# Experts of a vision tower: the router of the next image as units between chunks, expert weights spread by DMA onto the tokens of the third product

## The edit

`experts` is written anew. It loses its loops: a list of events (`experts_timeline`) gives the order, and each engine takes the events that are its own. The router of image b+1 is cut into units (`router_slots`) and these are placed between the chunks of image b's first five blocks; the router of image 0 comes first, alone. The third product, the second multiplication on VectorE and the split of the weights in three bfloat16 parts are gone. In their place the weights of an image are transposed, stored to DRAM, and loaded for each block with a partition broadcast into 64 partitions x 8 experts x 512 tokens; GpSimd multiplies the tokens with them into `fe`, and the second up product reads `fe` of its expert instead of `f`. Each expert is padded from 170 to 192 units, which makes 12 chunks; in every third chunk, where two experts meet, both up products are made in two halves of 64 units. The silu warm-up is gone, and the output is stored by SyncE.

```diff
+def router_slots(b):
+    slots = [[("load", b)], [], [], [("rms", b, 0)], [("scale", b, 0), ("rms", b, 1)]]
+    for j in range(UPS):
+        slots.append([("xt", b, j)] + [("scale", b, j + 1)] * (j + 1 < UPS))
+        slots.append([("logits", b, j)] + [("rms", b, j + 2)] * (j + 2 < UPS))
+    return slots + [[("most", b)], [], [("pick", b, 0)], [("pick", b, 1)], [("pick", b, 2)], [("wt", b)], [("base", b)], []]
...
+    for b in range(B):
+        beside, taken = (router_slots(b + 1) if b + 1 < B else []), 0
+        of = (BLOCKS - 2) * M_CHUNKS
+        for q in range(BLOCKS):
+            nb = b * BLOCKS + q
+            for k in range(M_CHUNKS):
+                if k == 0 and nb + 1 < B * BLOCKS:
+                    events.append(("spread", nb + 1))
+                if k == 4 and nb + 1 < B * BLOCKS:
+                    events.append(("scaled", nb + 1))
+                events.append(("up", nb, k))
+                at = q * M_CHUNKS + k + 1
+                while taken < min(at * len(beside) // of, len(beside)):
+                    events += beside[taken]
+                    taken += 1
+                events += late(nb * M_CHUNKS + k)
...
+                def spread(nb):
+                    b, q = divmod(nb, BLOCKS)
+                    sp.wait_ge(share_stored, START + 32 * (b + 1))
+                    if nb > 1:
+                        sp.wait_ge(fe_ready, START + nb - 1)
+                    rows = shares[b][:, q * QW:q * QW + width_of(nb)]
+                    sp.dma_start(spread_[nb % 2][C:P, :, 0:width_of(nb)], rows.partition_broadcast(C)).then_inc(spread_loaded[nb % 2], 16)
...
+                def scaled(nb):
+                    b, q = divmod(nb, BLOCKS)
+                    width = width_of(nb)
+                    pool.wait_ge(side_out, START + out_of("xt", b, q))
+                    if nb > 1:
+                        pool.wait_ge(up_ready, START + CHUNKS * (nb - 1))
+                    pool.wait_ge(spread_loaded[nb % 2], START + 16 * (nb // 2 + 1))
+                    whole = f[b % 2][C:P, q * QW:q * QW + width].unsqueeze(1).to_broadcast([C, E, width])
+                    pw.tensor_tensor(fe[nb % 2][C:P, :, 0:width], spread_[nb % 2][C:P, :, 0:width], whole, ALU.mult).then_inc(fe_ready, 1)
...
-                            v.tensor_tensor(product[u][:, 0:width], gate[u][:, 0:width], ps_b[u][:, 0:width],
-                                            ALU.mult).then_inc(product_ready, 1)
...
-                            v.tensor_tensor(hid[k % RH][:, 0:width], product[u][:, 0:width], ps_w[u][:, 0:width],
-                                            ALU.mult).then_inc(hid_ready, 1)
...
+                    v.tensor_tensor(hid[n % RH][:, 0:width], gate[u][:, 0:width], ps_b[u][:, 0:width], ALU.mult).then_inc(hid_ready, 1)
...
-                            nc.tensor.matmul(ps_w[u][:, 0:width], sel_b[:, units], weight_t[:, cols], start=True, stop=True).then_inc(up_ready, 1)
...
+                def up(nb, k):
+                    (b, q), width, n = divmod(nb, BLOCKS), width_of(nb), CHUNKS * nb + k
+                    u, cols = n % 2, slice(q * QW, q * QW + width)
+                    if k == 0:
+                        pe.wait_ge(fe_ready, START + nb + 1)
+                    if n >= 2:
+                        pe.wait_ge(hid_ready, START + n - 1)
+                    pe.sem_inc(taken, 1)
+                    parts = 2 if k % 3 == 1 else 1
+                    size = P // parts
+                    for h in range(parts):
+                        to, units = slice(size * h, size * (h + 1)), slice(k * P + size * h, k * P + size * (h + 1))
+                        e = (k * P + size * h) * E // HIDDEN
+                        mm.matmul(ps_a[u][to, 0:width], w_all[0:C, units], f[b % 2][0:C, cols], start=True, stop=True)
+                        ins = mm.matmul(ps_b[u][to, 0:width], w_all[C:P, units], fe[nb % 2][C:P, e, 0:width], start=True, stop=True)
+                    ins.then_inc(up_ready, 1)
```

More of the change, by code:

```diff
@@ L1913, in _ @@
                         does[kind](*which)
[L1916 to L1931, removed]
+M_CHUNKS = 12
@@ new lines, with experts_timeline, late @@
+M_LAG = 3
+M_BANKED = ("xt", "logits", "wt")
+def router_slots(b):
[4 more added lines that the diff above has]
+    return slots + [[("most", b)], [], [("pick", b, 0)], [("pick", b, 1)], [("pick", b, 2)], [("wt", b)], [("base", b)], []]
+def experts_timeline():
+    events = []
+    for slot in router_slots(0):
+        events += slot
+    events += [("spread", 0), ("scaled", 0)]
+    total = B * BLOCKS * M_CHUNKS
+    def late(n):
+        m, k = n - M_LAG, n % M_CHUNKS
+        nb = n // M_CHUNKS - 1
+        got = []
+        if k == 3 and nb >= 0:
+            got.append(("turn_sums", nb))
+        if m >= 0 and m % 2 == 0 and m < total:
+            got.append(("down", m))
+        if k == 1 and nb >= 0:
+            got.append(("copy", nb))
+        if k == 5 and nb >= 0:
+            got.append(("add", nb))
+            if nb % BLOCKS == BLOCKS - 1:
+                got.append(("store", nb // BLOCKS))
+        return got
+    for b in range(B):
[14 more added lines that the diff above has]
+                events += late(nb * M_CHUNKS + k)
+        assert taken == len(beside)
+    for n in range(total, total + 6):
+        events += late(n)
+    return events
@@ L1935, in experts @@
+def experts(nc, x2, base, out, shares, w_up, w_down, w_router, norm_col, rank_in, ident_in):
     tag = "moe"
     E = w_router.shape[1]
-    HIDDEN = w_1.shape[1]
+    HIDDEN = w_up.shape[1]
     CHUNKS = HIDDEN // P
-    LAG = 3
-    BLOCKS = QBLOCKS + 1
+    assert CHUNKS == M_CHUNKS and E * 3 == 2 * CHUNKS
+    timeline = experts_timeline()
+    number = {}
+    for e in timeline:
+        if e[0] in M_BANKED:
+            number[e] = len(number)
     with ExitStack() as ctx:
@@ L1943, in experts @@
         sb = lambda name, shape, dt=F32: sb_(f"{tag}_{name}", shape, dt)
+        both = lambda name, shape, dt=F32: [sb(f"{name}{u}", shape, dt) for u in range(2)]
         ps = lambda name, shape: ps_(f"{tag}_{name}", shape)
@@ L1946, in experts @@
         ident = sb("ident", [P, P])
-        ident_b = sb("ident_b", [P, P], BF16)
-        w_whole = [sb(f"w_whole{n}", [P, HIDDEN]) for n in range(2)]
+        w_all = sb("w_all", [P, HIDDEN])
         w2 = sb("w2", [P, CHUNKS, C])
[L1950 to L1954, removed]
+        wr, ncol, rank = sb("wr", [C, E]), sb("ncol", [P, 1]), sb("rank", [P, E])
+        half = sb("half", [P, UP])
         x = sb("x", [P, TILES, C])
-        acc = sb("acc", [P, TILES, C])
-        sq = sb("sq", [P, TILES, C])
+        acc = both("acc", [P, TILES, C])
+        sq = sb("sq", [P, UP, C])
         var, rstd = sb("var", [P, TILES]), sb("rstd", [P, TILES])
[L1960 to L1964, removed]
+        xs = both("xs", [P, UP, 2, C])
+        f = both("f", [P, SEQP])
+        logit, prob = sb("logit", [P, TILES, E]), sb("prob", [P, TILES, E])
         most, total = sb("most", [P, TILES]), sb("total", [P, TILES])
@@ L1967, in experts @@
         is_first, is_second, work = (sb(n, [P, TILES, E]) for n in ("is_first", "is_second", "work"))
-        gate = [sb(f"gate{n}", [P, QW]) for n in range(2)]
-        product = [sb(f"product{n}", [P, QW]) for n in range(2)]
-        RH = 5
+        share = sb("share", [P, E * TILES])
+        share_t = sb("share_t", [P, 2, P])
+        spread_ = both("spread", [P, E, QW])
+        fe = both("fe", [P, E, QW])
+        gate = both("gate", [P, QW])
+        RH = 6
         hid = [sb(f"hid{n}", [P, QW]) for n in range(RH)]
@@ L1974, in experts @@
         ps_b = [ps(f"ps_b{n}", [P, 512]) for n in range(2)]
-        ps_w = [ps(f"ps_w{n}", [P, 512]) for n in range(2)]
+        side = [ps(f"side{n}", [P, 512]) for n in range(2)]
         ps_o, ps_t = ps("ps_o", [P, 512]), ps("ps_t", [P, 512])
[L1977 to L1981, removed]
@@ L1987, in experts @@
+        spread_loaded = [sem(f"spread_loaded{u}") for u in range(2)]
         tile_view = lambda a, b: a[b].rearrange("(t p) c -> p t c", p=P)
-        tables = ((ident[:, :], ident_in), (w_whole[0][:, :], w_1), (w_whole[1][:, :], w_3), (w2[:, :, :], w_2),
-                  (sel[:, :], selector), (wr[:, :], w_router), (ncol[:, :], norm_col), (rank[:, :], rank_in))
+        tables = ((ident[:, :], ident_in), (w_all[:, :], w_up), (w2[:, :, :], w_down), (wr[:, :], w_router), (ncol[0:C, :], norm_col),
+                  (ncol[C:P, :], norm_col), (rank[:, :], rank_in))
@@ L1990, in experts @@
         CONSTS = 16 * len(tables)
[L1992 to L2003, removed]
+        ROWS_T = E * TILES - P
@@ L2005, in experts, with bank, room, out_of @@
+        width_of = lambda nb: QW if nb % BLOCKS < QBLOCKS else P
+        def bank(u):
+            return side[u % 2][:, :]
+        def room(u):
+            return max(u - 1, 0)
+        def out_of(*event):
+            return number[event] + 1
         begin()
@@ new lines, in store @@
```

(142 more changed lines are left out.)

227 lines of the change are left out of this document (55 added, 172 removed).

## The computation

```python
flat = _rmsnorm(x, ln2_w).reshape(-1, Cx)
probs = jax.nn.softmax(flat @ router_w.T, axis=-1)
tp, ti = jax.lax.top_k(probs, TOPK)
tp = tp / (jnp.sum(tp, axis=-1, keepdims=True) + 1e-09)
weights = jnp.sum(tp[..., None] * jax.nn.one_hot(ti, NE, dtype=flat.dtype), axis=1)
out = jnp.zeros_like(flat)
for e in range(NE):
    hh = jax.nn.silu(flat @ w1[e].T) * (flat @ w3[e].T)
    out = out + weights[:, e:e + 1] * (hh @ w2[e].T)
return x + out.reshape(Bx, Tx, Cx)
```

## The kernel as it stood

| what | value |
|---|---|
| time, median of 3 (lowest to highest) | 15184.48 us (15180.42 to 15188.07) |
| the profiled execution: time, span | 15180.49 us, 15178.4 us |
| mean granted TensorE clock of the span | 0.935 |
| share of the span: PE, ACT, DVE, POOL | 86%, 75%, 42%, 6% |
| logits, PE busy, all 8 images (L2137, 400 instructions) | 93.1 us |
| transposes of the tokens, PE busy, all 8 images (L2127, 104 and 96 instructions) | 28.6 us and 25.4 us |
| transposes of the output sums, PE busy (L2166, 200 instructions) | 34.8 us |
| DMA issue of moe_x, 800 KB | 5.4 us to landing |

### Its profile

The page is one execution under the profiler, slowest core; times in us unless marked ns, Lnnn a source line. Parts: engine busy times, 40 slices in busy tenths (PEclk is TensorE's granted clock), DMA queues, the critical chain, the costliest instruction groups (busy, mean ns, idle before and its releaser), DMA issues. The chain is left out here.

```text
span 15178.4 us, 277018 instructions
## 1 busy us (share of the span) xinstructions
PE 13022.5 (86%) x106548; PEld 4487.7 (30%) x106722; DVE 6332.0 (42%) x15439; ACT 11346.1 (75%) x14144; POOL 980.1 (6%) x1070
## 2 busy tenths in 40 slices
PE   5689989989998998999899899988776989887778
PEld 3432222323222332323233232321112333332222
DVE  5554443434344343334343333421004455436666
ACT  0078888898888889898988989899994666642222
POOL 1110000000000000000000000000001000000000
PEclk7699999999999999999999999999997898888888
DMA  0000000000000000000000000000000000010000
GB/s 17 14 8 9 10 9 9 5 12 9 8 5 13 7 7 12 8 8 6 13 8 7 12 8 8 7 8 5 1 1 11 16 12 16 12 23 13 13 13 6
DMA packets 519226, 148.13 MB, mean 10 GB/s; under 512 B 513939, under 2 KB 517566, under 8 KB 517974
## 3 DMA queue, kind: packets, MB, share of 16 engines
q1 hardware_dynamic: 492646, 124.36, 3.8%
q10 hardware_dynamic: 25328, 6.43, 0.2%
HBM read 71.92 MB, written 59.04 MB: 9 GB/s over the span
## 5 line engine op out<-in xcount | busy, mean ns | idle before, releaser
L1278 ACT ACTIVATE probs<-ring 128x898 f32<-128x898 f32 (+1 forms) x11200 | 9326.8, 942 | 1038.6 <-PE ring L1229 1013.8
L1213 PE MATMUL acc<-probs,v 128*5 128x449 f32 x44800 | 5353.1, 546 | 753.3 <-ACT probs L1278 678.0
L1229 PE MATMUL ring<-qt,kt 32*128 32x449 bf16 (+1 forms) x22400 | 2259.9, 362 | 155.7 <-ACT probs L1278 147.4
L1229 PEld LDWEIGHTS ring<-qt,kt 32*128 32x128 bf16 (+1 forms) x22400 | 635.9, 91 | 4549.0 <-ACT probs L1278 3733.6
L1908 ACT ACTIVATE ca_probs<-ca_ring 128x1024 f32<-128x1024 f32 (+4 forms) x1744 | 1267.2, 781 | 586.5 <-PE ca_ring L1853 402.1
L1213 PEld LDWEIGHTS acc<-probs,v 128*5 128x5 f32 x44800 | 709.7, 85 | 2175.4 <-issue 2109.5
L2218 ACT ACTIVATE moe_gate<-moe_ps_a 128x512 f32<-128x512 f32 (+1 forms) x616 | 339.9, 552 | 922.3 <-PE moe_ps_w L2179 922.3
L1875 PE MATMUL ca_acc<-ca_probs,ca_v 128*17 128x512 f32 (+4 forms) x6976 | 739.0, 499 | 29.5 <-issue 27.9
L1853 PE MATMUL ca_ring<-ca_qkt 128*128 128x512 bf16 (+4 forms) x3315 | 725.2, 332 | 35.6 <-ACT ca_probs L1908 18.5
L613 POOL TENSOR_TENSOR arena<-arena,hm 128x392 f32<-128x392 f32 x512 | 438.6, 887 | 4354.1 <-DVE arena L708 4311.8
L2178 PE MATMUL moe_ps_a<-moe_f,moe_w_whole 64*128 64x512 f32 (+1 forms) x1232 | 661.6, 618 | 29.5 <-DVE moe_hid L2109 23.5
(11 more groups left out here) (355 smaller groups left out, 12380.9 us busy)
## 6 DMA issues: line engine op xcount, KB each, us to landing
ca_x<-seq SPq DMA_DIRECT2D x16, 800.0 KB, 5.5
w_x<-tokens SPq DMA_DIRECT2D x512, 12.2 KB
tokens<-arena SPq DMA_DIRECT2D x512, 12.2 KB
w_x<-padded SPq DMA_DIRECT2D x512, 12.2 KB
padded<-arena SPq DMA_DIRECT2D x512, 12.2 KB
x<-seq SPq DMA_DIRECT2D x8, 800.0 KB, 5.4
moe_x<-x SPq DMA_DIRECT2D x8, 800.0 KB, 5.4
moe_acc<-base SPq DMA_DIRECT2D x8, 800.0 KB, 5.4
```

Of the source, the lines that this page charges most:

```text
L1213: ins = mm.matmul(acc[32 * h:32 * h + D + 1, 0:WIDTHS[qb]], v[b % 2][0:keys_of(t), t, 4 * hg + h, :], probs[0:keys_of(t), h % 2, 0:WIDTHS[ ...
L1229: ins = mm.matmul(ring[0:keys_of(t), n % RING, h % 2, 0:WIDTHS[qb]], kt[s % 2][rows, t * P:t * P + keys_of(t)], qt[s % 2][rows, qb * WIDE: ...
L1278: sc.activation(pb[n % PROBS][0:keys_of(t), :, 0:width], ring[0:keys_of(t), n % RING, :, 0:width], ACT.Exp).then_inc(exp_done, 1)
```

## Measured

Run time went down by 2.3%.

| kernel | median | lowest to highest | runs |
|---|---|---|---|
| before | 15182.45 us | 15180.33 to 15188.07 | 4 |
| after | 14835.73 us | 14829.94 to 14838.61 | 4 |

The ratio is 0.9771, with a 95% interval from 0.9754 to 0.9788: 347 us less. The forecast was 14780 us with a range up to 14910 us. The profiled execution of after took 14834.8 us, with a span of 14832.5 us and a mean granted clock of 0.942 (0.935 before).

The account below looks back on a forecast made before the run. TensorE was taken as the chunks' limit; blocks of 116 and 13 us, 9 us of router work and 13 us of stalls made 151 us an image, 59 less, 415 us over seven images: 14780 us, range 14690 to 14910.

Parts of the forecast that it names:

- the overlap of the routers: Experts: seven of eight routers laid beside chunks, leaving about 9 us an image of TensorE router work plus 13 us of stalls.
- The chunks: Experts: a chunk falls from 1.88 to 1.56 us; six full blocks of 12 chunks take 116 us, the short block 13 us.
- The third product: In each chunk on TensorE: it holds about 0.32 us, which dropping it saves.
- The doubt about the chunks in which two experts meet: Boundary chunks: if halves don't run side by side, each costs another 1.06 us, 27 us an image, near 14960 us.
- GpSimd's multiplication: Experts, each block: 8 x 512 elements cost 9.3 us on GpSimd, inside a block of 19 us.
- The start of image 0: Before image 0's first chunk: router, store, broadcast and multiplication cost about 12 us more, which its shorter chunks give back.
- The two ways to be wrong that had been named: Experts: GpSimd's multiplication and broadcast over 30 us a block, near 15230 us; or boundary halves not side by side, near 14960.

## Looking back

### Why the prediction was right, and which term was mis-sized

The change took the kernel from 15182.45 to 14835.73 us (ratio 0.9771, 0.9754 to 0.9788); the forecast was 14780 us, from 14690 to 14910 us. The direction and the order of size held. The forecast was made from the time of one image: 210.4 us before, 151 us forecast, 164.1 us measured over six images.

**The main cause of the gain is the cheaper chunk, and in it TensorE's third product, the one that spread the expert weights over the hidden units.** With the new chunks but each router ahead of its image, the kernel already took 14960.27 us, 232 us under the kernel before. Leaving the third product and one multiplication out of the kernel before took it to 14919.50 us, 271 us less; leaving out only the multiplication took it to 15143.18 us, 47 us less (26 to 61 us by its interval). So the third product was worth 224 us once the multiplication was gone: a full block fell from 21.78 to 17.63 us. The change also pads to 12 chunks and needs the broadcast and GpSimd's multiplication. That this is why its chunks brought 232 us and not 271 is argued, not shown; the 95% interval of either is some 25 us to each side.

The forecast counted on the overlap of the routers for most of the gain: of 59 us an image some 38 us, the 60 us of router before less the 22 us that it left for the overlapped one. Laying the routers beside the chunks brought 347 - 232 = 115 us. This order hangs on the disturbance that the overlap brought with it: against the kernel with seven eighths of GpSimd's multiplication left out (14648.51 us), the overlap is worth 14960.27 - 14648.51 = 312 us, more than the chunks.

**The chunks, forecast at 116 us for six full blocks and 13 us for the short one.** They measure 6 x 18.8 = 113 us and 9.7 us where nothing disturbs them, 6.5 us less in all. The third product had been priced at 0.32 us a chunk, by the starts of the instructions around it; over whole blocks it cost 0.38 us. The 1.88 us a chunk of the kernel before had been read from two chunks; its full block took 22.32 us for 11 chunks, 2.03 us each with the transposes of the sums, so the chunks had more to give than the forecast saw. The doubt about the chunks in which two experts meet did not come true: the four half products of 64 x 64 start within 0.02 us of each other. In the last image a pair of chunks with such a chunk in it takes 3.09 us and one without 2.93 us, 0.16 us more and not the 1.06 us feared.

By the Trainium skill (TensorEngine Tiling (Array Packing), "Key Properties") different tiles of the array can load weights and multiply in parallel; by that, the trace agrees: the four products 64x512 of one such chunk start at 13907.51, 13907.51, 13907.52 and 13907.53 us.

**The overlap, forecast at 22 us an image (9 us of TensorE's router work, 13 us of stalls), is the step that was mis-sized: it measured 164.1 - 122.5 = 41.6 us.** The forecast put GpSimd's multiplication at 9.3 us (it took 8.97 us) and took it as free, since it fits inside a block of 19 us. It fits, but it is not free. While it runs, a VectorE instruction that reads two operands from SBUF stands until it ends: the scaling of the tokens took up to 7.4 us instead of 0.42, the product of the probabilities 4.97 us on average instead of 0.37. Their excess is 84 x 1.06 + 14 x 3.55 + 7 x 4.61 = 171 us. VectorE works in order, so the multiplications of two chunks waited behind, and TensorE waited 163.6 us for them, at half clock for some microseconds afterwards. With GpSimd's multiplication cut into eight instructions, with the same arithmetic and the same broadcast, the kernel took 14693.12 us, 152 us less by the gains over before; with seven eighths of it left out and the broadcast kept, 14648.51 us, 197 us less, and an image took 138.8 us. There the router adds 138.8 - 122.5 = 16.3 us, inside the 22 us of the forecast. So the instruction that the forecast took as free cost 25.3 us an image, and the broadcast DMA is not its cause.

The Trainium skill (SBUF — State Buffer, "Who interferes with whom") says that a VectorE instruction with two SBUF inputs contends with a GpSimd instruction that reads SBUF, while one with at most one SBUF input, outside the 2-port modes, does not contend. By that rule the trace agrees: the multiplication into the hidden units (moe_hid) and that of the transposed tokens (moe_f), each with an operand in PSUM, kept 0.69 and 0.75 us under the same GpSimd instruction.

**Waiting and clock both had a share.** Over seven images, with the same matmuls, the kernel with seven eighths of the multiplication left out was 179 us shorter than the change: TensorE stood idle 130 us less, and was busy 49 us less, at a mean granted clock of 0.98 and not 0.91. In one stretch after TensorE had stood for 4.64 us the clock was at 0.50, and an up product took 1.19 us and not 0.69.

**The start of image 0** was forecast to give back what it cost, so that only the seven distances counted. In fact 347 us less 7 x 46.3 us leaves 23 us that were won at the start and the end of the experts; no run takes them apart.

**That the time was missed by only 56 us is in part luck.** The seven images missed their forecast by 7 x 13.1 = 92 us. The overlap alone missed by 19.6 us an image; the chunks, 6.5 us cheaper than forecast, covered a third of that, and the 23 us at the start and the end, of which the forecast knew nothing, a part of the rest.

**The two ways to be wrong that had been named** did not occur. GpSimd and the broadcast kept up: in the last image the blocks follow each other every 18.8 us with the next block's multiplication beside them. The halves ran side by side.

### What to carry to other kernels

When work moves to an idle engine, ask what its instruction holds while it runs, and for how long, besides whether it fits into the time. In this case a GpSimd instruction of 9 us on SBUF set the longest stall of the VectorE instructions with two SBUF operands; cutting it into eight won back 152 of 197 us with one loop. Before crediting an overlap, price it with the disturbance in it, and price separately the instruction that leaves the bottleneck engine: here that was the larger part. Take the price of a chunk from whole blocks: two chunks gave 1.88 us, a block of 11 gave 2.03.

### What the runs showed of the hardware that was not expected

- A two-operand VectorE instruction of 0.37 us, started 3.86 us into a GpSimd instruction of 8.91 us, ended 0.23 us after it (13833.52 against 13833.29 us).
- Squaring one tensor, with the same SBUF tensor as both operands, is held up too: a mean of 567 ns against 414 ns once GpSimd's shorter instructions ran beside it.
- Two operands in SBUF are not needed for it: with GpSimd's multiplication cut into eight, the multiply-and-add by constants on moe_var (128x4, one tensor, in SBUF on both sides) rose from a mean of 170 to 339 ns. The 14 of 42 that started under GpSimd's instructions took 0.67 us, where the others took 0.17.
- GpSimd took 8.97 us for 4096 elements of 64 partitions as one instruction, and 10.2 us as eight (490.1 us over 48 blocks), with VectorE's instructions coming in between.
- Leaving a 0.39 us matmul out of each chunk freed 0.38 us a chunk over whole blocks, although it had seemed to hold only 0.31 us from its start to the next one's.
